# Adapter keys with the projection weights streaming, and attention's first two tiles transposed inside the last inner tile

**Profile.** One profiled execution on the slowest core, in us unless ns is written; L12 is line 12 of the kernel. 1 busy time (PEld: TensorE's weight loads), 2 busy tenths in 40 slices (PEclk: granted clock), 3 DMA queues, 4 the chain that ended last, 5 costly groups with the idle time before them and its releaser, 6 DMA issues.

```text
span 1228.0 us, 20047 instructions
## 1 busy us (share of the span) xinstructions
PE 1176.1 (96%) x6780; PEld 857.3 (70%) x6780; DVE 810.6 (66%) x2088; ACT 598.0 (49%) x1031; POOL 356.2 (29%) x490
## 2 busy tenths in 40 slices
PE   6999999999898999999999999998899999999997
PEld 5878888888776555556655665554578788888886
DVE  5765655656756887788778877886545555565544
ACT  4533333323522676766676667675754333333332
POOL 5710000002331356644554455356335000000000
PEclk9999999999996999999999999999999999999999
DMA  6502011031021212222212221235033210200101
GB/s 210 164 26 86 1 44 60 0 141 56 16 95 39 90 61 75 72 80 81 83 64 84 81 85 58 89 115 167 28 104 105 69 60 1 102 0 17 52 1 52
DMA packets 55198, 86.42 MB, mean 70 GB/s; under 512 B 6660, under 2 KB 27780, under 8 KB 55108
## 3 DMA queue, kind: packets, MB, share of 16 engines
q1 hardware_dynamic: 54819, 84.76, 20.4%
q10 hardware_dynamic: 288, 0.52, 0.1%
HBM read 47.12 MB, written 12.58 MB: 49 GB/s over the span
## 4 chain that ended last, share of the span: by engine, by line
PE 88%; DVE 5%; ACT 3%; issue 2%; POOL 1%; DMA 1%; ACTq 0%; DVEq 0%; POOLq 0%
PE all_ps L365 13%; PE all_ps L338 12%; PE all_ps L340 12%; PE all_ps L339 12%; PE all_ps L1123 6%; PE all_ps L1108 6%; PE all_ps L1083 5%; PE all_ps L952 5%; PE all_ps L953 5%; PE all_ps L954 5%; PE all_ps L1131 1%; PE all_ps L1069 1%; PE all_ps L1051 1%; PE all_ps L314 1%; DVE small_prod L454 1%
## 5 line engine op out<-in xcount | busy, mean ns | idle before, releaser
L1509 DVE CUSTOM_DVE_ANT_0 all_ps<-all_ps,outer_parts_late 128x384 f32<-128x384 f32 (+3 forms) x512 | 241.8, 512 | 65.5 <-PE all_ps L1083 63.9
L338 PE MATMUL all_ps<-all_xT,weights_gate_up 128*128 128x512 f32 (+1 forms) x704 | 275.2, 391 | 1.0 <-DVE all_xT L434 1.0
L340 PE MATMUL all_ps<-all_xT,weights_gate_up 128*128 128x512 f32 (+1 forms) x704 | 274.4, 390 | 0.0
L339 PE MATMUL all_ps<-all_xT,weights_gate_up 128*128 128x512 f32 (+1 forms) x704 | 274.3, 390 | 0.0
L1297 ACT ACTIVATE inner_probs<-all_ps 128x512 f32<-128x512 f32 (+1 forms) x352 | 189.1, 558 | 116.4 <-PE all_ps L1108 112.3
L365 PE MATMUL all_ps<-outer_down,inner_inter 128*128 128x512 f32 (+1 forms) x704 | 167.4, 394 | 0.3 <-ACT small_sign L410 0.3
L454 DVE SCALAR_TENSOR_TENSOR small_prod<-small_sign,small_prod 128x512 f32<-128x512 bf16 (+1 forms) x120 | 91.9, 766 | 102.2 <-ACT small_sign L397 63.2
L338 PEld LDWEIGHTS all_ps<-all_xT,weights_gate_up 128*128 128x128 f32 (+1 forms) x704 | 130.5, 185 | 31.2 <-issue 2.3
L340 PEld LDWEIGHTS all_ps<-all_xT,weights_gate_up 128*128 128x128 f32 (+1 forms) x704 | 130.5, 185 | 29.5
L339 PEld LDWEIGHTS all_ps<-all_xT,weights_gate_up 128*128 128x128 f32 (+1 forms) x704 | 130.5, 185 | 29.4
L365 PEld LDWEIGHTS all_ps<-outer_down,inner_inter 128*128 128x128 f32 (+1 forms) x704 | 130.5, 188 | 27.2 <-ACT small_sign L410 0.5
(11 more groups left out here) (134 smaller groups left out, 1752.3 us busy)
## 6 DMA issues: line engine op xcount, KB each, us to landing
weights_stacks<-weights_parts SPq DMA_DIRECT2D x384, 64.0 KB
staging_raw<-in_w_gate_up SPq DMA_DIRECT2D x17, 512.0 KB, 3.6
h<-all_res SPq DMA_DIRECT2D x32, 256.0 KB, 2.1
all_xa<-h SPq DMA_DIRECT2D x8, 1024.0 KB, 5.7
all_res<-h SPq DMA_DIRECT2D x32, 256.0 KB, 2.7
staging_raw<-in_w_downT SPq DMA_DIRECT2D x20, 256.0 KB, 2.8
all_res<-in_x SPq DMA_DIRECT2D x16, 256.0 KB, 3.6
out_y<-all_res SPq DMA_DIRECT2D x16, 256.0 KB, 2.1
```

The lines of the kernel that those rows point to most:

```text
L338: pe.matmul(out, hi, xT[:, HI, k, :], start=(k == 0), stop=False)
L339: pe.matmul(out, hi, xT[:, LO, k, :], start=False, stop=False)
L340: mm = pe.matmul(out, lo, xT[:, HI, k, :], start=False, stop=(k == NK - 1))
L1509: ins = dve.tensor_tensor_reduce(scores, scores, late[:, T - m:T], 1.0, -3e38, ALU.add, ALU.max, top[:, g % 2, t, h:h + 1])
```

**Timings so far.**

- time, median of 3 runs: 1232.75 (1229.92 to 1236.91)
- the profiled execution: its own time, its span: 1229.71, 1228.0
- TensorE busy over the span: 96% (x6780)
- VectorE, ScalarE, GpSimd busy: 66%, 49%, 29%
- chain that ended last, by engine: PE 88%, DVE 5%, ACT 3%, issue 2%
- mean granted TensorE clock: 0.987
- longest wait of TensorE from 285 to 400 us: 3.2, for the first low part (L434)
- ScalarE, high part of a tile of 128 x 512 (L375): 590 ns
- VectorE, low part of a tile (L434): 689 ns
- VectorE, mask of the values, 80 x 512 (L1472): 679 ns
- VectorE, the keys' parts, 128 x 320 (L1414, L1416, L1420): 326, 493, 493 ns

**Computes.**

```python
def _silu(x): return jax.nn.silu(x)

def attention(x, w_attn, w_proj, adapter_wte, gating):      # 32 heads of 16, rotary embedding
    q, k, v = jnp.split(jnp.einsum('btc,oc->bto', x, w_attn), 3, axis=-1)
    ...
    attn = jax.nn.softmax(scores, axis=-1)                   # causal
    y = jnp.einsum('bhqk,bhkd->bhqd', attn, v)
    prefix = adapter_wte[None]                               # 10 rows
    aqkv = jnp.einsum('btc,oc->bto', prefix, w_attn)
    _, ak, av = jnp.split(aqkv, 3, axis=-1)
    ...
    ascores = jnp.einsum('bhqd,xhkd->bhqk', q, ak) / jnp.sqrt(C)
    ascores = gating[0] * jax.nn.softmax(ascores, axis=-1)
    y = y + jnp.einsum('bhqk,xhkd->bhqd', ascores, av)
    return jnp.einsum('btc,oc->bto', y.transpose(0, 2, 1, 3).reshape(B, T, C), w_proj)

def ffn(x, w_gate, w_up, w_down):                            # INTER = 1376, ternary weights
    xf = x / 128.0
    inter = jax.nn.silu(jnp.einsum('bsh,ih->bsi', xf, w_gate)) * jnp.einsum('bsh,ih->bsi', xf, w_up)
    inter_q = jnp.trunc(jnp.clip(inter * 128.0, -128.0, 127.0)).astype(jnp.int8)
    down = jnp.einsum('bsi,hi->bsh', inter_q.astype(jnp.float32), w_down)
    return jnp.trunc(jnp.clip(down * 128.0, -128.0, 127.0)).astype(jnp.int8)

x = x + 0.5 * ffn(_layernorm(x), ...)
x = x + attention(_layernorm(x), ...)
x = x + 0.5 * ffn(_layernorm(x), ...)
```

**Change tried.** Two things are changed. The keys are computed like the values: the adapter's embedding (80 columns, ten rows repeated for eight heads) is the loaded operand and 512 columns of the projection weights stream, 12 products in all; VectorE masks the 80 x 512 result into `a_T`, TensorE turns it in four transposes (the new step `akT`), and VectorE copies the result out of PSUM and cuts it as before. And attention's first two tiles are transposed ahead of the last inner tile of the first feed-forward's last batch; ScalarE cuts each high part as soon as the last up half has passed that part of `all_xT`, VectorE the low parts ahead of its truncation of the tile before the last, and the statistics and normalised tiles of attention's input start one inner tile earlier. The first q and k products also change PSUM banks with each other.

```diff
--- before.py
+++ after.py
@@ -159,11 +159,11 @@
             [("inter", [P, NJ, T], F32R)],
             [("probs", [P, 10 * T], F32), ("a_prob", [P, NT * 8, NA], F32), ("ident_b", [P, P], BF16),
              ("rsum", [P, NT, GH], F32), ("a_sum", [P, NT * 8], F32)])
-        (self.staging,), (self.aw, self.raw_aw, self.ak_rest, self.av_mask, self.ak_mask, self.gate) = space(
+        (self.staging,), (self.aw, self.raw_aw, self.av_mask, self.ak_mask, self.gate) = space(
             "staging", 6 * C,
             [("raw", [P, 6 * C], F32)],
-            [("aw", [P, 2, NK, 8 * NA], F32R), ("raw_aw", [P, NK, 8 * NA], F32), ("ak_rest", [P, NK * 8 * NA], F32),
-             ("av_mask", [8 * NA, P], F32), ("ak_mask", [P, 8], F32), ("gating", [P, 1], F32)])
+            [("aw", [P, 2, NK, 8 * NA], F32R), ("raw_aw", [P, NK, 8 * NA], F32), 
+             ("av_mask", [8 * NA, P], F32), ("ak_mask", [8 * NA, P], F32), ("gating", [P, 1], F32)])
         (self.w_dn,), (self.w_proj, self.yT, self.v, self.o_cols, self.parts_late, self.top, self.top_neg,
                        self.top_rest) = space(
             "outer", 2 * NJ * C,
@@ -225,7 +225,7 @@
             [sem(f"{name}{i}") for i in range(2)] for name in ("raw_gu_loaded", "raw_dn_loaded", "res_loaded"))
         self.s_gu_hi, self.s_gate_lo, self.s_up_lo, self.s_dn_hi, self.s_dn_lo = map(
             sem, ("gu_hi", "gate_lo", "up_lo", "dn_hi", "dn_lo"))
-        self.s_lo = sem("xT_lo")
+        self.s_lo, self.s_passed = sem("xT_lo"), sem("xT_passed")
         self.s_gate, self.s_up, self.s_silu, self.s_prod = map(sem, ("gate", "up", "silu_done", "product"))
         self.s_sign, self.s_inward, self.s_halves, self.s_whole, self.s_inter = map(
             sem, ("sign", "inward", "halves", "whole", "inter_cast"))
@@ -324,7 +324,7 @@
                 if t == NT - 1:
                     last.then_inc(sh.s_tr, 1)
 
-    def half_tile(self, pe, b, j, which, bank, free, done, cut):
+    def half_tile(self, pe, b, j, which, bank, free, done, cut, passed=0):
 
         xT = self.sh.xT
         wait(pe, free, b * NJ + j - 1)
@@ -338,13 +338,15 @@
             pe.matmul(out, hi, xT[:, HI, k, :], start=(k == 0), stop=False)
             pe.matmul(out, hi, xT[:, LO, k, :], start=False, stop=False)
             mm = pe.matmul(out, lo, xT[:, HI, k, :], start=False, stop=(k == NK - 1))
+            if k < passed:
+                mm.then_inc(self.s_passed, 1)
         mm.then_inc(done, 1)
 
     def gate(self, pe, b, j):
         self.half_tile(pe, b, j, 0, GATE + j % 2, self.s_silu, self.s_gate, self.s_gate_lo)
 
-    def up(self, pe, b, j):
-        self.half_tile(pe, b, j, 1, self.up_bank(b, j), self.s_prod, self.s_up, self.s_up_lo)
+    def up(self, pe, b, j, passed=0):
+        self.half_tile(pe, b, j, 1, self.up_bank(b, j), self.s_prod, self.s_up, self.s_up_lo, passed)
 
     def down(self, pe, b, t, first, inner=range(NJ)):
         inter, w_dn = self.sh.inter, self.sh.w_dn
@@ -483,10 +485,13 @@
 
 
 
-    def inner_pe(self, pe, b):
+    def inner_pe(self, pe, b, early=0):
         for j in range(NJ):
+            if j == NJ - 1:
+                for k in range(early):
+                    self.transpose_x(pe, b + 1, k)
             self.gate(pe, b, j)
-            self.up(pe, b, j)
+            self.up(pe, b, j, early if j == NJ - 1 else 0)
 
     def outer_pe(self, pe, b, first, ahead):
         for t in range(NT):
@@ -500,13 +505,17 @@
             else:
                 self.down(pe, b, t, first)
 
-    def inner_act(self, act, b, between=None, last=True):
+    def inner_act(self, act, b, between=None, last=True, early=0):
         for j in range(NJ):
             if j:
                 self.sign_inner(act, b, j - 1)
             self.silu_inner(act, b, j)
             if between:
                 between(j)
+            if j == NJ - 1:
+                for k in range(early):
+                    act.wait_ge(self.s_passed, k + 1)
+                    self.cut_hi(act, b + 1, k)
             if j:
                 self.cast_inner(act, b, j - 1)
         if last:
@@ -521,9 +530,12 @@
                 self.scale(act, b, k - 1)
         self.scale(act, b, NT - 1)
 
-    def inner_dve(self, dve, b, start, ahead, last=True):
+    def inner_dve(self, dve, b, start, ahead, last=True, early=0):
         for j in range(NJ):
             self.multiply_inner(dve, b, j)
+            if j == NJ - 2:
+                for k in range(early):
+                    self.cut_lo(dve, b + 1, k)
             if last or j < NJ - 1:
                 self.truncate_inner(dve, b, j)
             if ahead and start <= j < start + NT:
@@ -633,15 +645,15 @@
 LONG_BANK = {("qk", 0, 0): 1, ("qk", 0, 1): 0, ("qk", 1, 0): 1, ("qk", 1, 1): 0, ("qk", 2, 0): 1, ("qk", 2, 1): 1,
              ("qk", 3, 0): 1, ("qk", 3, 1): 0, ("v", 0): 0, ("v", 1): 0, ("v", 2): 1, ("v", 3): 0,
              ("proj", 0): 1, ("proj", 1): 0, ("proj", 2): 1, ("proj", 3): 0}
-SHORT = ("xt", "ak", "av", "ascore", "amix", "aout", "mrow", "oT", "yt")
-SET_UP = ("constants", "lastsign", "lasttrunc", "lastcast", "cut_aw", "ones", "masks", "ak", "av")
+SHORT = ("xt", "ak", "akT", "av", "ascore", "amix", "aout", "mrow", "oT", "yt")
+SET_UP = ("constants", "lastsign", "lasttrunc", "lastcast", "cut_aw", "ones", "masks", "ak", "akT", "av")
 BEFORE_FIRST = ("load", "stats", "rstd", "normal", "xt", "xlo")
 
 
 def bank_of(b, *step):
 
     if b == 0 and step[0] == "qk" and step[1] < 3:
-        return SPARE + step[2]
+        return SPARE + 1 - step[2]
     return LONG_BANK.get(step)
 
 
@@ -660,7 +672,7 @@
 def opening():
 
     return [
-        ("constants",), ("fx", 0), ("fx", 1), ("lastsign",), ("qk", 0, 0, 0), ("fx", 2), ("fx", 3), ("cut_aw",), ("qk", 0, 0, 1),
+        ("constants",), ("lastsign",), ("qk", 0, 0, 0), ("fx", 2), ("fx", 3), ("cut_aw",), ("qk", 0, 0, 1),
         ("lasttrunc",), ("qk", 0, 0, 2), ("qk", 0, 0, 3), ("qk", 0, 1, 0), ("turn", 0, 0, 0), ("sum", 0, 0), ("turn", 0, 0, 1),
         ("stack", 0), ("turn", 0, 0, 2), ("turn", 0, 1, 0), ("qk", 0, 1, 1), ("lastcast",), ("qk", 0, 1, 2), ("qk", 0, 1, 3),
         ("turn", 0, 1, 1), ("turn", 0, 1, 2), ("hi", 0), ("rest", 0), ("fstore", 0), ("low", 0), ("mid", 0), ("fout", 0),
@@ -668,7 +680,7 @@
         ("qk", 1, 0, 1), ("stack", 1), ("qk", 1, 0, 2), ("qk", 1, 0, 3), ("fstore", 2), ("qk", 1, 1, 0), ("sum", 1, 0),
         ("qk", 1, 1, 1), ("qk", 1, 1, 2), ("turn", 1, 0, 0), ("qk", 1, 1, 3), ("turn", 1, 0, 1), ("turn", 1, 0, 2), ("ones",),
         ("turn", 1, 1, 0), ("turn", 1, 1, 1), ("turn", 1, 1, 2), ("fdown", 2), ("fout", 2), ("fdown", 3), ("fout", 3),
-        ("qk", 2, 0, 0), ("av",), ("qk", 2, 0, 1), ("masks",), ("qk", 2, 0, 2), ("qk", 2, 0, 3), ("sum", 1, 1), ("ak",),
+        ("qk", 2, 0, 0), ("av",), ("qk", 2, 0, 1), ("masks",), ("qk", 2, 0, 2), ("qk", 2, 0, 3), ("sum", 1, 1), ("ak",), ("akT",),
         ("fstore", 3), ("max", 0, 0), ("max", 0, 1), ("ascore", 0), ("max", 0, 2), ("max", 0, 3), ("max", 0, 4), ("max", 0, 5),
         ("max", 0, 6), ("hi", 1), ("stack", 2), ("v", 0, 0), ("rest", 1), ("max", 0, 7), ("v", 0, 1), ("low", 1), ("mid", 1),
         ("v", 0, 2), ("v", 0, 3), ("vcopy", 0), ("max", 0, 8), ("qk", 2, 1, 0), ("max", 0, 9), ("max", 0, 10), ("neg", 0),
@@ -759,7 +771,8 @@
     q_stack, k_stack = (stacks[:, :, :, which, :] for which in range(2))
     v, probs, o_cols, rsum, cos, sin = sh.v, sh.probs, sh.o_cols, sh.rsum, sh.cos, sh.sin
     aw, ak, av, a_T, a_prob, a_max, a_sum = sh.aw, sh.ak, sh.av, sh.a_T, sh.a_prob, sh.a_max, sh.a_sum
-    raw_aw, ak_rest, ak_mask, av_mask = sh.raw_aw, sh.ak_rest, sh.ak_mask, sh.av_mask
+    raw_aw, ak_mask, av_mask = sh.raw_aw, sh.ak_mask, sh.av_mask
+    ak_rest = raw_aw[:, :, :].rearrange("p k a -> p (k a)")
     ident_b, gate, late = sh.ident_b, sh.gate, sh.late
     top, top_neg, top_rest, parts_late, top_rows = sh.top, sh.top_neg, sh.top_rest, sh.parts_late, sh.top_rows
     o_part = o_cols[:, 0:NT * GH * HD].rearrange("p (t h d) -> p t h d", t=NT, h=GH)
@@ -975,7 +988,7 @@
             f1.inner_pe(pe, b)
             f1.outer_pe(pe, b, False, True)
         pe.wait_ge(f1.s_lo, f1.lo_done(NB - 1, NK - 1))
-        f1.inner_pe(pe, NB - 1)
+        f1.inner_pe(pe, NB - 1, 2)
 
         for step in steps:
             b, kind, *a = step
@@ -1007,13 +1020,19 @@
             if kind == "ak":
                 out = take_short(step)
                 pe.wait_ge(s_aw_lo, 1)
+                for k in range(NK):
+                    mm = three(out[0:8 * NA, :], lambda part: aw[:, part, k, :],
+                               lambda part: w[:, part, k, C:2 * C], k == 0, k == NK - 1)
+                mm.then_inc(s_ak_mm, 1)
+            if kind == "akT":
+                out = take_short(step)
+                pe.wait_ge(*short_read(b, "ak"))
                 for c in range(NK):
-                    for k in range(NK):
```

(42 more changed lines are left out.)

**Forecast.** TensorE was taken to set the pace around the first feed-forward's end, its lost time being lost for the whole kernel. Gains 2.2 + 4.0 + 1.8 = 8.0 us, so 1232.75 - 8.0 is about 1224.7 us, range 1217 to 1231.

**After the run.** Run time stayed within half a per cent, down by 0.46%.

The changed kernel takes 1227.4 us (median of 18 executions, 1222.7 to 1231.68) against 1232.69 us (18 executions, 1229.92 to 1237.39): ratio 0.9954, 95% interval 0.994 to 0.9968. It is faster by 0.5%, 5.3 us by the medians. Timed again on another occasion, beside other kernels, it took 1223.89 (6 executions) against 1232.7 us (17), ratio 0.9934 (0.9909 to 0.9958). The two intervals overlap.

What follows compares the result with a forecast made beforehand.

Steps and rivals of the forecast that it cites:

- the two places of the gain: Where feed-forward meets attention, gain 2.2 us, and the computation of the keys, gain 4.0 us.
- faster by over 0.5%: Outcome for the whole kernel's time, given chance 0.64; within 0.5% had 0.32, slower by over 0.5% had 0.04.
- the join: Feed-forward meeting attention: first two tiles transposed and split early, third piece near 328.7 instead of 330.9, gain 2.2 us.
- the keys and the clock: Key products to adapter scores 7.6 instead of 11.6 us, gain 4.0; better clock for the products that follow, 1.8 us.
- The chain from the key products to the scores: Products 2.8, mask 0.7, transposes 0.7, copy 0.5, cutting 2.0, handovers about 0.9 us in series: 7.6 us.
- The term for the clock: Behind the keys: streaming 512 columns should keep the clock up longer, 1.8 us gained in the products that follow.
- a new wait of 2.4 us: Ahead of the third q,k piece: last two tiles split only behind the feed-forward's late truncation, cast, product and sign.
- The way in which it could have ended slower: VectorE's later truncation and added copy hold up first down products and score maxima: about 1236 us; slower by over 0.5%, 0.04.

**Why the prediction was right, and where its terms were off.**

The prediction was 1224.7 us in a range of 1217 to 1231, a gain of 8.0; measured were 1227.4 us and 5.3 us (ratio 0.9954), and 1223.9 against 1232.7 us when the change was timed again (0.9934). The direction, the range and the two places of the gain were right. The "faster by over 0.5%" that it favoured is met by the second timing and just missed by the first. In the first trace of the change the terms come out lower: 8.0 less 1.1 at the join and 0.9 at the keys and the clock leaves the 6.0 us that the first copy into `a_T` gained; two low stretches of the clock late in the kernel, which the prediction did not have, took 3.1 back.

**The main cause.** The keys as 12 products with the weights streaming bring most of it: with this part alone the kernel took 1227.8 us against 1233.5 (ratio 0.9953, 0.9936 to 0.9969). From the first key product to the first adapter scores 11.56 us became 6.82, in all three traces that have it. Two things make that up. Old: 48 products at 0.111 us at full clock are 5.3 us, and 2.7 pass from their end to the scores, 8.0 together; so 1.2 of the 4.7 us are less work on the path. The other 3.5 are, by this sum, the clock: the granted clock fell to 0.50 (1.2 of 2.4 GHz) 1.7 us into the old keys, where the spacing of the products went from 0.11 to 0.21 us, and was back only some 17 us later. The timeline of the kernel before shows the step:

```profile
368.71 0.25 PE L952 MATMUL all_ps<-staging_aw,weights_qkv 128*128 128x10 f32 x1
368.82 0.25 PE L953 MATMUL all_ps<-staging_aw,weights_qkv 128*128 128x10 f32 x1
...
369.28 0.35 PE L953 MATMUL all_ps<-staging_aw,weights_qkv 128*128 128x10 f32 x1
369.49 0.35 PE L954 MATMUL all_ps<-staging_aw,weights_qkv 128*128 128x10 f32 x1
```

How much the moment of the fall weighs is seen without any sum: with only the two tiles moved ahead and the same 48 key products, the clock fell 3.9 us into them instead of 1.7, and the same instructions took 9.52 us instead of 11.56. With the keys streaming the clock was still at 1.0 when the scores started, in all three traces, and low for only 6.8 us behind it. Among the timed executions of one kernel the time goes down by about 1 us for each 0.001 of mean clock (fitted over 28 executions of the kernel before, 18 of the changed one). With the keys' part alone, timed beside those 28, the mean clock was 0.9884 against 0.9838, so about 4.5 of the 5.6 us between the two means, 1233.7 and 1228.1, go with the clock, and about 1.1 with less work and shorter waits. That agrees with the 3.5 and 1.2 of the trace in kind, not in size.

The Trainium skill, page "TensorE: Matmul & The Clock Gate", section "LDWEIGHTS (loading the stationary operand)", has the time of a load go by the number of columns loaded; by its formula an estimate for these is 128 / 1.2 or 107 ns. The trace agrees at the full clock: 0.11 us a product, with 10 or with 80 columns streaming.

**The chain from the key products to the scores was sized a little high.** The prediction added up 7.6 us from the first key product to the scores; 6.82 were measured. The mask, the transposes, the copy and the four cutting operations stand in the series in which it put them; the cutting took 1.7 us from first start to last end and not 2.0, and the four transposes 0.5 and not 0.7.

**The term for the clock was put in the wrong place.** The prediction took all 4.0 us at the keys for work saved and added 1.8 for a better clock in what follows, a size for which it had no row. What follows hardly gained: from the scores to the first copy into `a_T`, the next mark behind them, 17.04 us became 16.87. The clock's share lay within the keys. The two terms together, 5.8, stand against 4.9 measured (28.60 us from the first key product to that copy became 23.69).

**The join depends on the clock, which the prediction left out there.** The join is where the last inner tile meets the first q and k products. The prediction foresaw that the first q and k product would follow at once, that a new wait of 2.4 us would stand ahead of the third piece, and that this piece would start near 328.7; the product came at 323.78, right behind the last inner tile, the wait was 2.0 and the piece started at 328.21. Before, the third piece started at 330.67 (the prediction read 330.9):

```profile
330.67 0.63 PE L952 MATMUL all_ps<-all_xT,weights_qkv 128*128 128x512 f32 x1
```

Yet the gain carried to the keys was 1.2 us in the trace of the change, not 2.2, because the prediction compared two moments on different sides of a low stretch: before, the third piece had most of the low stretch behind it, and now all of it lies on dense products, the third piece's last and those behind it. In four of the six traces with the tiles ahead the clock did not fall there at all, and then the gain was 2.8 us. With the 3.2 us wait of before it fell in both traces. So 2.2 lies between the two values that the same code gives, and that it does is luck. The tiles ahead alone gave a ratio of 0.9971 (0.9955 to 0.9987), an interval that overlaps with that of the keys alone. Beside the keys, which alone gave 0.9953, they add nothing that the first timing can tell apart (0.9954); the second (0.9934) allows it.

**The way in which it could have ended slower did not happen.** VectorE's later truncation and its added copy held nothing up: the four down tiles moved forward by 1.1 to 1.5 us with all else.

**What was gained early was partly given back late in the trace.** In the first trace of the change everything stood 6.0 to 6.2 us earlier through the four batches of attention, and 3.1 at the end. Two low stretches of 3.4 us, near 861 and 895 us, took 3.1 us back in code that was not changed. They fell in both traces of the whole change, and in that of the keys alone, but also, one or both, in those of four kernels that had the tiles ahead and keys as narrow products; the one trace of the kernel before has neither. That they belong to the change is not shown and not excluded.

**What stays open.** Why the clock falls in the key stretch. It is not the width of the products: with 80 columns instead of 10 it fell at the same distance, about 4 us, and for the same 13.7 us. Nor does it suffice that the narrow products are few: with 12 of them it fell at nearly the same distance, 2.8 us behind their end, with the wait for VectorE in between, and was low for 10.2 us. So whether the products or the waits around them bring the fall is not told apart. And dense products mixed in among them, one for every four, did not hold it: 20.5 us. What the three traces with 6.8 us have in common is that all key products stream 512 columns. The Trainium skill, page "TensorE: Matmul & The Clock Gate", section "What's actually happening", says that the moments at which the clock is set run freely and do not start with the kernel. That agrees with the join, where the same code kept its clock in one execution and lost it in the other; no run here shows the moments themselves.

**What to carry to other kernels.**

A product that loads a full set of weights for a few columns costs the time of the load, and here 48 such products also went with a clock at half speed for 13.7 to 20.5 us; let the large operand stream and transpose the small result, even if that puts a mask, four transposes and a copy in series. When a step is moved past a low stretch of the clock, compare the same stage at its end and not one instruction on either side. And do not take one trace for the size of a gain below 1%: the traces of one and the same change, held against one trace of before, said 3.1 and 4.4 us where the medians said 5.3 and 8.8.

**What the runs showed of the hardware that was not expected.**

- TensorE busy without a gap and the clock at 0.50: from 370 to 375 us the kernel before had PE busy for 5.00 of 5.00 us, with products of 10 columns; with a product of 512 columns mixed in for every four narrow ones it fell too, about 4 us from the keys' start.
- Added work cost double where the clock had fallen: 2.7 us of dense products at full clock among the keys moved the scores by 5.3 us.
- Streaming 80 columns instead of 10 behind a load of 128 x 128 f32 cost nothing: 0.11 us for each product in both.
